# Running score maxima a batch ahead, and moving an eviction to VectorE, in a four-part transformer kernel

**Profiler page.** How to read it: one execution, slowest core, us unless ns; L and a number is a source line. 1 busy time by engine, 2 the same in 40 slices (tenths; PEclk the granted TensorE clock), 3 DMA queues, 4 the chain that set the end, 5 groups by cost and what they waited for, 6 DMA issues and landing times.

```text
span 530.3 us, 8924 instructions
## 1 busy us (share of the span) xinstructions
PE 406.0 (77%) x3658; PEld 242.5 (46%) x3658; DVE 318.1 (60%) x581; ACT 217.8 (41%) x302; POOL 46.8 (9%) x54
## 2 busy tenths in 40 slices
PE   2496899989989999998996745478991678886470
PEld 1162655556555656464652323254651136664140
DVE  4847975858676767676739554624444235553427
ACT  1311346564646565655542333256630224441220
POOL 4040022020201101020003000100000000000000
PEclk9955689999999999999697777688997679998766
DMA  8900221314040505030000000000000000000000
GB/s 223 245 26 0 67 79 45 100 37 110 17 131 2 144 1 145 2 88 2 1 1 0 1 0 1 0 1 1 2 0 0 1 0 1 1 2 2 0 0 20
DMA packets 7098, 19.91 MB, mean 38 GB/s; under 512 B 2065, under 2 KB 2065, under 8 KB 7057
## 3 DMA queue, kind: packets, MB, share of 16 engines
q1 hardware_dynamic: 7058, 19.34, 14.3%
HBM read 9.83 MB, written 0.26 MB: 19 GB/s over the span
## 4 chain that ended last, share of the span: by engine, by line
PE 60%; DVE 17%; ACT 8%; issue 5%; DMA 4%; SPq 3%; POOL 2%; ACTq 0%; POOLq 0%; DVEq 0%
PE PS L589 57%; DVE mxp L1079 5%; ACT ctxf L469 3%; DVE sm L1046 2%; DMA arena<-k 2%; PE PS L922 2%; DMA ctxf<-in_ctx 2%; SPq L276 1%; SPq L264 1%; DVE o L1261 1%; DMA qd<-mhl 1%; PE PS L817 1%; DVE sm L1292 1%; POOL qd L349 1%; ACT yq L543 1%
## 5 line engine op out<-in xcount | busy, mean ns | idle before, releaser
L1079 DVE TENSOR_REDUCE mxp<-PS 112x1 f32<-112x500 f32 x192 | 121.7, 675 | 39.5 <-PE PS L589 39.3
L451 ACT ACTIVATE arena<-PS 125x896 f32<-125x896 f32 x96 | 86.7, 913 | 23.1 <-PE PS L589 22.6
L589 PE MATMUL PS<-arena,qd 96*112 96x500 f16 x192 | 78.3, 429 | 7.5 <-DVE mxp L1079 4.2
L589 PE MATMUL PS<-arena 125*32 125x112 f32 x1536 | 59.8, 276 | 1.9 <-ACT arena L451 1.3
L589 PE MATMUL PS<-qd,arena 98*125 98x224 f16 x384 | 56.3, 275 | 2.7 <-DMA qd<-mhl 2.7
L589 PEld LDWEIGHTS PS<-arena 125*32 125x32 f32 x1536 | 35.6, 113 | 33.5 <-issue 23.3
L589 PEld LDWEIGHTS PS<-qd,arena 98*125 98x125 f16 x384 | 44.0, 143 | 13.6 <-issue 5.1
L589 PEld LDWEIGHTS PS<-arena,qd 96*112 96x112 f16 x192 | 26.5, 139 | 38.4 <-DVE mxp L1079 22.5
L469 ACT ACTIVATE ctxf<-PS,wa,sm 128x1500 f32<-128x1500 f32 x16 | 25.6, 1598 | 39.6 <-PE PS L589 39.6
L589 PE MATMUL PS<-turned,wb 128*128 128x512 f32 (+1 forms) x80 | 33.2, 540 | 9.0 <-ACT tmp L567 3.3
L589 PE MATMUL PS<-ctxf,wa 97*128 97x500 f32 x48 | 30.2, 724 | 12.1 <-DMA ctxf<-in_ctx 10.3
(11 more groups left out here) (209 smaller groups left out, 519.3 us busy)
## 6 DMA issues: line engine op xcount, KB each, us to landing
arena<-k SPq DMA_DIRECT2D x96, 93.8 KB, 2.2
ctxf<-in_ctx SPq DMA_DIRECT2D x8, 562.5 KB, 14.5
wb<-in_b SPq DMA_DIRECT2D x6, 722.0 KB, 4.4
wa<-in_a SPq DMA_DIRECT2D x1, 463.5 KB, 3.5
x<-in_x SPq DMA_DIRECT2D x1, 256.0 KB, 2.8
qd<-mhl SPq DMA_DIRECT2D x16, 1.8 KB
out_x<-nat SPq DMA_DIRECT2D x1, 256.0 KB, 2.1
ctxf<-in_ctx SPq DMA_DIRECT2D x1, 46.9 KB
```

The costliest lines, as they stand in the source:

```text
L451: act.activation(pt[t % 3][0:KT, :].rearrange("r (k n) -> r k n", k=2), PS[0:KT, STB + 2 * (t % 2):STB + 2 * (t % 2) + 2, 0:448], ACT.Exp) ...
L589: return pe.matmul(out, lhsT, rhs, start=start, stop=stop, **kw)
L1079: dve.tensor_reduce(mxp[:, j:j + 1], PS[0:PAIR, piece_bank(j, attend), 0:CW], AX.X, ALU.max)\
```

**Timings so far.**

| | us |
|---|---|
| median of 2 runs | 535.47 |
| lowest, highest | 533.26, 537.67 |
| the profiled execution's own time | 532.11 |
| its span | 530.3 |
| busy: TensorE, VectorE, ScalarE | 406.0, 318.1, 217.8 |

**Computes.**

```python
# B=8 sequences, 56 queries of width 128, contexts of 1500 x 96, 16 heads of 8
x = x + tanh(g_xattn[0]) * cross_attention(layernorm(x), ctx_768)       # softmax over 1500 keys
x = x + tanh(g_ffn[0])   * attention_and_experts(layernorm(x))          # 8 experts and a shared one
x = x + tanh(g_xattn[1]) * ternary_cross_attention(layernorm(x), ctx_768)
x = x + tanh(g_ffn[1])   * spiking_ffn(layernorm(x))

# cross_attention
q, k, v = split(x @ Wq + bq), split(y @ Wk + bk), split(y @ Wv + bv)
out = softmax(q @ k.T / sqrt(8)) @ v @ Wo + bo

# every linear of ternary_cross_attention; d2v, img and att run over all 8 x 1500 context rows
qW = sign(W) * (abs(W) > 0.5 * w_scale)
qx = clip(round(x / i_scale), -128, 127)        # i_scale = max(abs(x)) / 127
out = (qx @ qW.T) * (w_scale * i_scale) + b
```

**Change tried.** Key stacks and queries have three buffers instead of two, so a batch's pieces may begin in slot 8 of the batch two ahead of it. Pieces are spread two to a slot (three in slots 0 to 7 of the first batch). The input DMAs are split and reordered, and TensorE no longer waits for all contexts. The queries lose the separate scaled copy (`qf`); the scale goes into the exponential. Features of all batches are made in batches 4 to 7 from a 97-row product whose last row is the column sum. Batch 1's values and batch 2's keys are made before the first score. Behind attention, the kv products lose their `negoff` products; `kvn` is evicted by VectorE, which adds the negative column sums, and not by ScalarE.

```diff
...
+        VALUES, KEYS, TURN = (0, 2, 4, 6), (5, 7, 9), 8
+        QBANK = (6, 7, 6, 7)
+        K0BANK, K1BANK, K2BANK = (3, 4, 5), (R2, 3, 4), (R2, 3, 4)
+        V0BANK, V1BANK = (5, 6, 7, R2), (5, 6, 3, 4)
+        FROM = [0, 1, 2, 2, 4, 4, 6, 6]
+        FEATURES = {4: (1, 3, 11), 5: (1, 3, 5, 7, 9, 11), 6: (1, 3, 5, 7, 9, 11), 7: (1, 2, 3, 4, 5, 6, 7, 8, 9)}
+        FIRST = {4: 0, 5: 3, 6: 9, 7: 15}
+        def pieces_at(b, t):
+            if t < TURN:
+                if b + 1 >= B:
+                    return []
+                return [(b + 1, 3 * t + i) for i in range(3)] if b == 0 else [(b + 1, 8 + 2 * t + i) for i in range(2)]
+            return [(b + 2, 2 * (t - TURN) + i) for i in range(2)] if b + 2 < B else []
+        def feature_at(b, t):
+            return FIRST[b] + FEATURES[b].index(t) if t in FEATURES.get(b, ()) else None
...
+            context(0, 1)
+            sp.dma_start(wa[:, half:], d_a[:, half:]).then_inc(S("wa_loaded"), 16)
+            context(1, 2)
+            stack(0)
+            context(2, 4)
+            stack(1)
+            shift(0)
+            stack(2)
+            context(4, 6)
+            context(6, 8)
+            for b in range(B - 1):
+                if b < 6:
                     sp.dma_start(wb[:, b * WBC:b * WBC + WBC], d_b[:, b * WBC:b * WBC + WBC])\
-                        .then_inc(S("wb_loaded"), 16)
-                if prepare:
-                    sp.wait_ge(S("mhl_ready"), b + 2)
-                    for r in range(2):
-                        sp.dma_start(qd[1 - p][96 + r:97 + r, :].rearrange("o (a n) -> o a n", a=H // 2),
-                                     mhl[:, r, :]).then_inc(S("m_sent"), 16)
-            pipeline(sp, step)
+                        .then_inc(S("wb_first" if b < 2 else "wb_loaded"), 16)
+                shift(b + 1)
+                if b + 3 < B:
+                    stack(b + 3)
...
+            def piece(n, i):
+                block, c = i // NC, i % NC
+                if n == 0 and i % (2 * NC) == 0:
+                    pe.wait_ge(S("qd_ready"), block // 2 + 1)
+                    pe.wait_ge(S(f"first{block // 2}"), 48)
+                if n and i == 0:
+                    pe.wait_ge(S("qd_ready"), G + n)
+                    pe.wait_ge(*stacked(n))
+                if n * NS + i >= 2:
+                    pe.wait_ge(S("s_maxed"), n * NS + i - 1)
+                mm(PS[0:BR, R0 + i % 2, 0:CW], qd[n % 3][0:96, BR * block:BR * block + BR],
+                   ks[n % 3][0:96, block // 2, CW * c:CW * c + CW]).then_inc(S("s_made"), 1)
...
+            def features(f):
+                n = f // NC
+                pe.wait_ge(S("y_ready"), n + 1)
+                mm(PS[:, R2, 0:CW], T("d2v", 128)[0:97], f16view(yq[n % 2], CW * (f % NC), CW, 97))\
+                    .then_inc(S("vis_made"), 1)
...
-            pe.wait_ge(S("qf_ready"), G)
-            pe.wait_ge(S("ones"), 1)
-            for n in range(1, B):
-                pe.wait_ge(S(f"ctx{n}_loaded"), 16)
...
+            piece(0, 0)
+            piece(0, 1)
+            keys(1, 0, K1BANK[0])
+            piece(0, 2)
+            piece(0, 3)
+            pe.wait_ge(S("k2_ready"), 1)
+            keys(1, 1, K1BANK[1])
+            piece(0, 4)
+            piece(0, 5)
...
+            turn_max(0, PVB)
+            pe.wait_ge(S("k2_ready"), 5)
+            keys(2, 1, K2BANK[1])
+            pe.wait_ge(S("k2_ready"), 6)
+            keys(2, 2, K2BANK[2])
+            values(1, 0, V1BANK[0])
+            values(1, 1, V1BANK[1])
+            pe.wait_ge(S("k2_ready"), 8)
+            values(1, 2, V1BANK[2])
+            pe.wait_ge(S("k2_ready"), 9)
+            values(1, 3, V1BANK[3])
+            pe.wait_ge(S("stack_ones"), 1)
+            pe.wait_ge(S("v_ready"), 8)
+            scores(0)
+            for b in range(B):
+                n, m = b + 1, b + 3
+                for t in range(NT):
+                    k = b * NT + t
+                    if k + 1 < B * NT:
+                        scores(k + 1)
+                    for of, i in pieces_at(b, t):
+                        piece(of, i)
+                    if t in KEYS and m < B:
                         c = KEYS.index(t)
-                        if c:
-                            pe.wait_ge(S("k2_ready"), b * NC + (2 * NC + c))
+                        if b == 0 and c < 2:
+                            pe.wait_ge(S("k2_ready"), m * NC + c)
+                        elif c < 2:
+                            pe.wait_ge(S("v_ready"), n * 4 + 3 + c)
                         else:
-                            pe.wait_ge(S("v_ready"), b * 4 + 8)
-                            if not attend:
-                                pe.wait_ge(S("turned"), 1)
-                        keys_of(b + 2, c)
-                    if prepare and t == TURN:
-                        if attend:
-                            pe.wait_ge(S("vis_ready"), b * NC + (NC + 2))
+                            pe.wait_ge(S("mhl_ready"), n + 1)
+                        keys(m, c, R2)
+                    weighted(k)
...
-                mm(PS[:, 5 + c, 0:CW], w, f16view(yq[n % 2], CW * c, CW), stop=False)
-                last = mm(PS[:, 5 + c, 0:CW], w, negoff[:, 0:CW], start=False)
+                last = mm(PS[:, 5 + c, 0:CW], w, f16view(yq[n % 2], CW * c, CW), stop=name == "kv")
+                if name == "img":
+                    last = mm(PS[:, 5 + c, 0:CW], w, negoff[:, 0:CW], start=False)
...
-                mm(PS[0:KT, bank, :], negoff[:, 0:KT], T("att", 128).unsqueeze(1).broadcast_to([128, 4, 128]), stop=False,
-                   skip_group_check=True)
                 for k in range(4):
                     u = 4 * j + k
-                    last = mm(PS[0:KT, bank, 128 * k:128 * k + 128], f16view(yq[n % 2], KT * u, KT), T("att", 128),
-                              start=False, skip_group_check=True)
+                    last = mm(PS[0:KT, bank, 128 * k:128 * k + 128], f16view(yq[n % 2], KT * u, KT), T("att", 128))
...
-                        for j in range(NC):
-                            act.wait_ge(S("kvn_made"), n * NC + (2 * NC + j + 1))
-                            act.activation(kvn[0:KT, n * NT + 4 * j:n * NT + 4 * j + 4, :],
-                                           PS[0:KT, 3 + (n * NC + j) % 2, :].rearrange("r (t c) -> r t c", t=4), ACT.Copy)\
-                                .then_inc(S("kvn_ready"), 1)
-                        feature("kv", n, satt, bias("att"))
+                        feature("kv", n, 1.0, cneg)
...
+                        for j in range(NC if n < B else 0):
+                            dve.wait_ge(S("kvn_made"), n * NC + (2 * NC + j + 1))
+                            dve.tensor_tensor(kvn[0:KT, n * NT + 4 * j:n * NT + 4 * j + 4, :],
+                                              PS[0:KT, 3 + (n * NC + j) % 2, :].rearrange("r (t c) -> r t c", t=4),
+                                              ncs.unsqueeze(1).broadcast_to([KT, 4, 128]), ALU.add).then_inc(S("kvn_ready"), 1)
...
```

More of the change, by code:

```diff
@@ L209, in build, with stacked @@
         block = ctx.enter_context(nc.Block())
[L211 to L227, removed]
-            if not attend:
[L229 to L236, removed]
+        VALUES, KEYS, TURN = (0, 2, 4, 6), (5, 7, 9), 8
[13 more added lines that the diff above has]
+            return FIRST[b] + FEATURES[b].index(t) if t in FEATURES.get(b, ()) else None
+        def stacked(n):
+            return S(f"stacked{n % 3}"), 192 * (n // 3 + (1 if n % 3 else 0))
         IMG = B
@@ L250, in _, with context @@
             sp.dma_start(x[:, :, :], d_x).then_inc(S("x_loaded"), 16)
-            sp.dma_start(wa[:, :], d_a).then_inc(S("wa_loaded"), 16)
+            half = pa["rest"][0]
+            sp.dma_start(wa[:, 0:half], d_a[:, 0:half]).then_inc(S("wa_first"), 16)
             sp.dma_start(ctxf[DC:DC + 1, :, :], d_ctx[DC:DC + 1]).then_inc(S("ones_loaded"), 16)
[L253 to L258, removed]
+            def context(lo, hi):
+                sp.dma_start(ctxf[0:DC, lo:hi, :], d_ctx[0:DC, lo:hi, :]).then_inc(S(f"ctx{lo}_loaded"), 16)
@@ L278, in _, with shift @@
-            pipeline(sp, step)
+                        sp.dma_start(ks[n % 3][32 * slot:32 * slot + 32, g, :], k12[n % 2][32 * g:32 * g + 32, part, :])\
+                            .then_inc(stacked(n)[0] if n else S(f"first{g}"), 16)
+            def shift(n):
+                sp.wait_ge(S("mhl_ready"), n + 1)
+                if n >= 3:
+                    sp.wait_ge(S("st_made"), (n - 2) * NT)
+                for r in range(2):
+                    sp.dma_start(qd[n % 3][96 + r:97 + r, :].rearrange("o (a n) -> o a n", a=NB),
+                                 mhl[:, r, :]).then_inc(S("m_sent"), 16)
@@ L364, in _ @@
[L364 to L380, removed]
+            queries(1)
@@ new lines, in _ @@
+            queries(2)
+            for p in range(2):
+                link(pool.memset(yq[p][DC:DC + 1, :], MAGIC16))
```

(198 more changed lines are left out.)

506 lines of the change are left out of this document (218 added, 288 removed).

**Predicted.** The prediction took TensorE to bound the eight attention batches, with VectorE limiting the gain. It subtracted 28 us up to the last score and 4 us behind attention from 535 us, giving 503 us, range 488 to 519.

**After the run.** The kernel now needs 4.9% less time.

The changed kernel takes 504.28 us (median of 11 runs, 501.62 to 508.99); the kernel before, over 10 runs, takes 532.85 us. The ratio is 0.9514, 95% interval 0.9469 to 0.9558: faster. The profiled execution has a span of 502.2 us against 530.3 us, 28.1 us less. Times inside a kernel are from such profiled executions. The ratios leave out executions in which the chip was in a slower state, so they differ a little from the ratio of the medians.

The account below looks back on a forecast made before the run.

Parts of the forecast that it names:

- TensorE bounds the batches, VectorE and ScalarE have room: Eight attention batches: TensorE is busy 23.5 of each 25 us at full clock; ScalarE and VectorE have room.
- Maxima a batch ahead and the third buffer, 8 us, as waits taken away: Attention batches: waits at each batch's start and bunching in three of eight slots go, 1 us a batch, 8 us.
- 24 offset products fewer, about 6 us: Attention batches: 24 offset products leave, 0.37 us each at most and overlapped, so about 6 us.
- Keys of batch 2 and values of batch 1 out of the batches, 6.6 us: Attention batches: these keys (3.2 us) and values (3.4 us) are made before the first score instead.
- The first batch is no shorter, since VectorE has 32 maxima, keys and magnitudes to do, about 27 us: Batch 0: VectorE limits the gain with 32 maxima, 21.6 us, plus keys and magnitudes, about 27 us.
- First score at 49 us, 7 us earlier: Ahead of attention: earlier maxima, less keys and values made first partly at half clock, bring the first score 7 us forward.
- the 13 forecast: Ahead of the first score: first batch's maxima need one context and half the weights, so begin some 13 us earlier.
- Behind attention, 4 us: Behind attention: 48 offset products leave TensorE, about 12 us, but VectorE takes 24 passes of about 0.68 us; 4 us net.
- the base of 535 us: Whole kernel before the change: the time of 535 us from which the forecast gains were subtracted.

**Why the prediction was right in its total, and wrong in four of its steps.**

The prediction said 503 us and the kernel takes 504.28. It took 32 us off a time of 535; measured were 28.6 us off 532.85, and the profiled spans differ by 28.1 us: 0.5 ahead of the first score, 26.6 from first to last score, 1.0 behind it.

**The main cause is the placing of the score pieces (the 112 x 500 products whose maxima VectorE takes), together with the work that it lets come out of the batches.** With three pieces in each of eight slots and none a batch ahead, all else of the change kept, the kernel took 518.77 us, and first to last score 202.1 us instead of 187.1. All of that lies in batches 1 to 6 (counted from 0): they take 163.2 us before the change, 143.2 after it, and 163.7 with the changed kernel's pieces bunched, though TensorE is then busy 5.0 us less than before. Bunched, the work taken out turns into waits for VectorE's maxima (13.6 us from first to last score); spread two to a slot over twelve slots, it shortens the batches. It is not that TensorE waited less for maxima than before the change: 4.2 us before, 4.6 after. What the placing would give with the old work left in, no run shows. The other gain from first to last score is 5.7 us in batch 0 (33.0 to 27.3 us) and 0.9 us in batch 7.

- *TensorE bounds the batches, VectorE and ScalarE have room.* Right by the shares: in batches 1 to 6 TensorE was busy 151.5 of 163.2 us, VectorE 115.7. But the bunched run has less TensorE work in the same time, so there the order of pieces and maxima bounds a batch, which the step left out. After the change TensorE is busy 24.19 and VectorE 23.66 of the 25 us from 80 to 105.
- *Maxima a batch ahead and the third buffer, 8 us, as waits taken away.* The waits came out near it: TensorE's idle time fell from 15.1 to 9.4 us from first to last score, and from 11.7 to 4.3 us in batches 1 to 6. What the placing is worth was mis-sized: 15.0 us, since without it the saved work would not have shown. The third buffer's own share was not isolated. Key stacks held TensorE up for 2.6 us in 80 to 250 us before; with two-buffer waits for the whole stack and bunched pieces it stood still for about 5 us a batch, and the kernel took 577.67 us.
- *24 offset products fewer, about 6 us.* Wrong step. With the 24 products put back the kernel took 505.66 us, and first to last score 0.6 us more than in the changed kernel's trace, 2.0 us more than in the fastest trace with the same batches. I took a product's time on a busy engine for time on the path, but these products now stand in batches 4 to 7, where TensorE has room in part.
- *Keys of batch 2 and values of batch 1 out of the batches, 6.6 us.* The same rows stand in front of the first score now. No run moved them alone, so what they gave stays open.
- *The first batch is no shorter, since VectorE has 32 maxima, keys and magnitudes to do, about 27 us.* The 27 us is right, 27.3, and it is VectorE that sets it: TensorE waits 4.5 us for maxima there. "No shorter" is wrong: the batch took 33.0 us before. There VectorE had five context magnitudes (8.12 us from 53.41 us on) and the scales and weights to do first, its first maximum came at 63.5 us, 7.6 us after the first score, and the granted clock was 0.85; it is 1.00 now. These 5.7 us stand in no term of the sum, unless the values of batch 1, which left this batch, are counted.
- *First score at 49 us, 7 us earlier.* Wrong by 6.4 us: 55.4 us. The pieces began 10.5 us earlier, near the 13 forecast, but the way from there to the first score grew by 10 us. The windows from the first piece to the last maximum, before and after, and from there to the first score after:

```profile
32.40:52.10 19.70, 16.08 (x30) 6.43 (x30) 16.18 (x27) 1.76 (x3) 0.00 (x0) 0.50 0.00 0
22.00:46.50 24.50, 20.20 (x56) 10.47 (x56) 17.95 (x29) 4.47 (x9) 8.75 (x10) 0.66 0.54 126
46.50:55.40 8.90, 8.02 (x30) 5.87 (x30) 2.65 (x6) 3.14 (x6) 0.00 (x0) 0.60 0.19 45
```

TensorE now does 56 products among the first pieces instead of 30, 4.9 us more, and behind the last maximum one block of keys and values of 7.65 us, so that this part takes 8.9 us instead of 3.8. What kept the pieces from beginning still earlier is in part GpSimd's memsets: they held VectorE's layer norm from 6.16 to 11.6 us. Moving them cut the layer norm from 5.46 to 1.12 us, and first piece and first score came 2.2 us earlier. One such memset stood there before the change as well, with a layer norm of 3.59 us; the change made it two. The Trainium skill, page "SBUF — State Buffer", section "Who interferes with whom", says that a VectorE operation in a 2-port mode and a GpSimd operation need the same pair of ports, that whoever starts first holds it for its whole instruction, and that the other is fully blocked. The trace agrees with the blocking: the four operations ended at 11.62 us, 0.2 us behind two memsets that ended at 11.46. That they run in that mode no run here shows.
- *Behind attention, 4 us.* Wrong step: 1.0 us. Forty-eight fewer offset products relieved TensorE (busy 5.51 us in an expert step before, 4.46 after), but I priced the evictions by VectorE (its passes that take the key-major kv products out of PSUM) at 8 of the 12 us, when they cost more than the products saved: an expert step with them takes 5.95 us, and took 5.51 before. With ScalarE evicting again, and its 24 products back, the kernel took 495.81 us: the move is a loss of 8.5 us inside a change that gains 28. From the last score to the end of the expert steps with kv it is 118.6 us before, 119.6 after the change and 111.0 with ScalarE evicting. The rest, up to the end, went from 142.1 to 140.0 us, for which no run has a cause.

Steps too large (7, 6 and 4 us where 0.5, 0.6 to 2.0 and 1.0 came) were made up by the placing (8 where it was worth 15.0) and by the 5.7 us of batch 0, and the base of 535 us was 2 us too long. That the total came out within 1.3 us is luck.

**What to carry to other kernels.**

Where one engine checks each product of another through two banks, spread those pairs evenly over the loop, even into the batch before. A loop with TensorE busy 90% still gave 15 of 202 us by order alone. Work taken out of a loop shows only if the order lets it: six batches with 5.0 us less TensorE work took 163.7 us, as before, until the pairs were spread. Three pieces in a row, beside late key stacks, cost the clock as well. Moving an eviction takes work off a full engine, but look at the new engine's order: what stands behind the eviction there, and who waits for that. Price work that you remove where it will stand after the change, not where it stood. And measure a repeated step from one of its instructions to the same one a step later, or two kernels are compared over unequal work.

**What was not expected of the hardware.**

- The granted clock fell with the order of the same work. It was 0.99 from first to last score in the changed kernel (187.1 us), 1.00 with the pieces bunched but set apart (202.1 us), 0.88 with standstills of about 5 us at the batch starts (255.5 us), and 0.56 with three pieces in a row as well (355.3 us).
- Two memsets by GpSimd of 2 partitions x 3000 columns, 2.6 us each, stretched a layer norm's four operations from 1.12 to 5.46 us. A write to two partitions was enough to hold VectorE up.
